# One reordering of three engines' steps, and the attention values laid out by GpSimd, in a fused cross-attention and fp4 FFN kernel

**Profiler page.** The page is one execution under the profiler, slowest core; times in us unless marked ns, Lnnn a source line. Parts: engine busy times, 40 slices in busy tenths (PEclk is TensorE's granted clock), DMA queues, the critical chain, the costliest instruction groups (busy, mean ns, idle before and its releaser), DMA issues.

```text
span 295.5 us, 9425 instructions
## 1 busy us (share of the span) xinstructions
PE 252.0 (85%) x3331; PEld 192.4 (65%) x3331; DVE 245.5 (83%) x610; ACT 228.4 (77%) x490; POOL 183.5 (62%) x368
## 2 busy tenths in 40 slices
PE   0699787889999999999999998999999999975897
PEld 0697665556666666666666666666666666754786
DVE  5364857899999999999999999999999999866651
ACT  2316686999999999999999998999999998863320
POOL 5633545577676666666666666766666675566431
PEclk9999995999999999999999999999999999999999
DMA  4994000000000000000000000000000000000000
GB/s 134 320 333 144 3 3 2 0 2 0 3 21 3 18 2 21 3 18 2 21 3 19 2 21 2 20 0 22 3 18 2 20 4 18 2 20 1 21 18 20
DMA packets 11582, 9.55 MB, mean 32 GB/s; under 512 B 720, under 2 KB 10768, under 8 KB 11536
## 3 DMA queue, kind: packets, MB, share of 16 engines
q1 hardware_dynamic: 11536, 8.95, 10.2%
HBM read 6.85 MB, written 2.10 MB: 30 GB/s over the span
## 4 chain that ended last, share of the span: by engine, by line
POOL 28%; issue 27%; PE 23%; ACT 11%; DVE 8%; DMA 1%; POOLq 1%; SPq 0%; DVEq 0%; ACTq 0%
POOL gq L319 10%; PE s_ps L707 7%; POOL ln_pow L362 7%; PE gate_ps L796 7%; ACT g_abs L460 5%; POOL ln_var L358 5%; ACT q_rows L381 3%; PE up_ps L731 3%; DVE ln_stats L669 2%; POOL ln_slope L370 2%; PE rows_ps L697 2%; DVE ln_mv L675 2%; POOL g_scaled L334 1%; PE s_ps L736 1%; DMA bias_col<-in_L_xattn_b_dram 1%
## 5 line engine op out<-in xcount | busy, mean ns | idle before, releaser
L707 PEld LDWEIGHTS s_ps<-k_rows,q_rows 26*128 26x128 f32 x512 | 34.7, 191 | 27.1 <-ACT k_rows L381 19.6
L697 PE MATMUL rows_ps<-ident_f,q_split 128*128 128x128 f32 x256 | 41.5, 286 | 8.5 <-POOL q_split L327 8.5
L707 PE MATMUL s_ps<-k_rows,q_rows 26*128 26x128 f32 x512 | 43.8, 290 | 5.3 <-DVE neg_max L578 1.5
L334 POOL TENSOR_TENSOR g_scaled<-g_in,g_inv 128x480 f32<-128x480 f32 x34 | 34.1, 1004 | 18.7 <-DVE g_inv L543 18.5
L634 DVE TENSOR_REDUCE neg_max<-s_ps 128x8 f32<-128x1024 f32 x32 | 39.2, 1225 | 7.6 <-PE s_ps L707 7.6
L578 DVE TENSOR_REDUCE neg_max<-s_ps 128x8 f32<-128x1024 f32 x32 | 39.0, 1219 | 6.7 <-PE s_ps L707 6.7
L711 PE MATMUL st_ps<-qm_rows,k_rows 28*128 28x128 f32 x512 | 42.9, 285 | 0.0
L319 POOL TENSOR_TENSOR gq<-g_grid,g_scale 128x480 f32<-128x480 bf16 x34 | 34.1, 1003 | 6.3 <-DVE g_grid L551 6.3
L358 POOL TENSOR_TENSOR ln_var<-ln_mv,eps 128x2 f32<-128x2 f32 x37 | 15.5, 418 | 36.0 <-DVE ln_mv L675 34.0
L723 PE MATMUL o_ps<-probs,v_pad 128*32 128x128 f32 x1024 | 35.4, 280 | 2.1 <-ACT probs L393 2.0
L697 PEld LDWEIGHTS rows_ps<-ident_f,q_split 128*128 128x128 f32 x256 | 29.1, 144 | 10.6 <-issue 8.5
(11 more groups left out here) (95 smaller groups left out, 630.4 us busy)
## 6 DMA issues: line engine op xcount, KB each, us to landing
kv_all<-in_ctx_dram SPq DMA_DIRECT2D x1, 3072.0 KB, 20.3
out_dram<-x_all SPq DMA_DIRECT2D x16, 128.0 KB, 1.8
kv_all<-in_ctx_dram SPq DMA_DIRECT2D x1, 768.0 KB, 7.1
x_all<-in_x_dram SPq DMA_DIRECT2D x1, 384.0 KB, 4.9
kv_all<-in_ctx_dram SPq DMA_DIRECT2D x1, 256.0 KB, 3.5
w_raw<-in_L_ffn_w_down_dram SPq DMA_DIRECT2D x1, 176.0 KB, 4.1
x_all<-in_x_dram SPq DMA_DIRECT2D x1, 128.0 KB, 2.1
w_raw<-in_L_ffn_w_gate_dram SPq DMA_DIRECT2D x1, 128.0 KB, 3.3
```

Of the source, the lines that this page charges most:

```text
L334: nc.gpsimd.tensor_tensor(blocks(g_scaled[:, :]), blocks(g_in[:, :]), each_block(g_inv[:, :]), ALU.mult).then_inc(grid_vec[G_SCALED], 1)
L697: last = nc.tensor.transpose(rows_ps[:, i, :], src[:, 4 * i:4 * i + 4].rearrange("p h s d -> p (h s d)").bitcast(F32), ident_f[:, :])
L707: last_s = nc.tensor.matmul(s_ps[:, e, i, :], q_rows[at, n % 2, i, :], k_rows[at, n % 3, i, :], start=True, stop=True)
```

**Old kernel.**

| what | value |
|---|---|
| median time | 299.6 us |
| the profiled execution: time, span | 297.29 us, 295.5 us |
| PE busy | 252.0 us (85%) |
| DVE busy | 245.5 us (83%) |
| ACT busy | 228.4 us (77%) |
| POOL busy | 183.5 us (62%) |
| granted TensorE clock, mean | 0.988 |

**Task.**

```python
# x: (32, 128, 128) f32, ctx: (32, 128, 256) f32; 16 heads of 8; w_gate, w_up: (352, 128), w_down: (128, 352)
k_mem, v_mem = split(ctx, 2, axis=2)
Q = split_heads(layernorm(x)) * 8 ** -0.5
logits = einsum('bhqd,bhkd->bhqk', Q, split_heads(k_mem)) + b, masked beyond seq_len
x = x + merge_heads(softmax(logits) @ split_heads(v_mem))

def fp4_quant_dequant(x):              # per block of 16
    scale = maximum(max(abs(xb)) / 6.0, 1e-12)
    return _GRID[searchsorted(_MID, abs(xb / scale))] * sign(xb) * scale
def fp4_linear(x, w):
    return einsum('bsk,nk->bsn', fp4_quant_dequant(x), fp4_quant_dequant(w))

y = layernorm(x)
h = silu(fp4_linear(y, w_gate)) * fp4_linear(y, w_up)
x = x + fp4_linear(h, w_down)
```

**Change tried.** On PE the second product group (c = 1) and the transposes of the attention output now come ahead of the gq transposes. On ACT the first group's exponential comes ahead of the gq copy and tanh ahead of the k rows copy, and the two value copies are gone; POOL does them in one operation, after k's low part and ahead of the residual add, for which `v_pad` has a row of 160 per group of four heads, so that one strided view reaches all places. On DVE the first norm's statistics and aggregation and the output add move from around the block maxima of the grid to behind the attention normalization, and the second norm's statistics come ahead of the fp4 shift; its aggregation stays behind the shift.

```diff
-        v_pad = sb("v_pad", [P, 2, H, 32], F32)
+        v_pad = sb("v_pad", [P, 2, PC, 160], F32)
...
-            return v_pad[:, o].rearrange("p (i e c) w -> p i e c w", e=2, c=CH)
+            return v_pad[:, o].rearrange("p i (e x w) -> p i e x w", e=2, x=5)[:, :, :, 0:3:2, :]
...
 # gpsimd: k_split low part, then
+                n = t
+                if here(n):
+                    if n == 0:
+                        pool.wait_ge(vec_const, VEC_CONSTANTS)
+                    if n in FIRST_OF:
+                        pool.wait_ge(kv_loaded[FIRST_OF[n]], 16)
+                    wait(pool, pv_done, n - 1)
+                    copy(v_places(n % 2)[:, :, :, :, 0:DH],
+                         kv_all[:, n, U:2 * U].rearrange("p (i e c d) -> p i e c d", i=PC, e=2, c=CH)).then_inc(v_laid, 1)
...
 # scalar: o_cols copy, then
                 n = t
                 if here(n):
+                    wait(act, st_done[0], n + 1)
                     wait(act, pv_done, n - 1)
-                    v = kv_all[:, n, U:2 * U].rearrange("p (i e c d) -> p i e c d", e=2, c=CH, d=DH)
-                    copy(v_places(n % 2)[:, :, 0, :, 0:DH], v[:, :, 0])
-                    copy(v_places(n % 2)[:, :, 1, :, 16:16 + DH], v[:, :, 1]).then_inc(v_laid, 1)
+                    nc.scalar.activation(probs[:, n % 2, 0], st_ps[...], ACT.Exp).then_inc(exp_done[0], 1)
 # gq_t copy
-                n = t
-                if here(n):
-                    wait(act, st_done[0], n + 1)
-                    wait(act, pv_done, n - 1)
-                    nc.scalar.activation(probs[:, n % 2, 0], st_ps[...], ACT.Exp).then_inc(exp_done[0], 1)
 # q_rows copy, g_abs
+                n = t - 3        # tanh (th)
 # k_rows copy
-                n = t - 3        # tanh (th)
...
 # vector: maxima 0, g_in (F_H)
-                n = t + 4        # bn_stats(ln1_stats)
-                n = t - 6        # x_all += down_ps
 # G_AMAX
-                n = t + 4        # bn_aggr(ln_mv LN1)
 # G_SCALE, G_INV, maxima 1, o_inv, NM_H, o_norm, NM_L
+                n = t + 4        # bn_stats(ln1_stats)
+                n = t - 6        # x_all += down_ps
+                n = t + 4        # bn_aggr(ln_mv LN1)
-                n = t - 2        # G_SHIFTED
                 n = t - 1        # bn_stats(ln2_stats)
+                n = t - 2        # G_SHIFTED
                 n = t - 1        # bn_aggr(ln_mv LN2)
...
 # weigh
-                                                    v_pad[:, p, 4 * i + 2 * e + c, :], probs[:, p, c, e * PC + i, :],
+                                                    v_pad[:, p, i, 64 * e + 32 * c:64 * e + 32 * c + 32], probs[:, p, c, e * PC + i, :],
...
 # tensor: scores_and_turned(n, m, 0), qm turn, down product, weigh, then
+                scores_and_turned(n, m, 1)
+                # o_ps transposes (o_turned)
                 # gq transposes (gq_turned)
-                scores_and_turned(n, m, 1)
-                # o_ps transposes (o_turned)
                 # q turn, gate product, k turn, up product
```

More of the change, by code:

```diff
@@ L197, in cross_attention_fp4_ffn @@
         stored = sem("stored")
-        CONSTANTS, VEC_CONSTANTS = 16, 6
+        CONSTANTS, VEC_CONSTANTS = 16, 4
         block = stack.enter_context(nc.Block())
@@ L424, in step @@
                 if here(n):
+                    wait(act, st_done[0], n + 1)
                     wait(act, pv_done, n - 1)
-                    v = kv_all[:, n, U:2 * U].rearrange("p (i e c d) -> p i e c d", e=2, c=CH, d=DH)
-                    copy(v_places(n % 2)[:, :, 0, :, 0:DH], v[:, :, 0])
-                    copy(v_places(n % 2)[:, :, 1, :, 16:16 + DH], v[:, :, 1]).then_inc(v_laid, 1)
+                    nc.scalar.activation(probs[:, n % 2, 0], st_ps[:, :, :, :].rearrange("p e i q -> p (e i) q"), ACT.Exp).then_inc(exp_done[0], 1)
                 if t == 2:
@@ L443, in step @@
                     copy(gq_t[:, :, :].rearrange("p c s -> p (c s)"), gq_ps).then_inc(gq_kept, 1)
-                n = t
-                if here(n):
-                    wait(act, st_done[0], n + 1)
-                    wait(act, pv_done, n - 1)
-                    nc.scalar.activation(probs[:, n % 2, 0], st_ps[:, :, :, :].rearrange("p e i q -> p (e i) q"), ACT.Exp).then_inc(exp_done[0], 1)
                 n = t + 2
@@ L460, in step @@
                     nc.scalar.activation(g_abs[:, :], g_scaled[:, :], ACT.Abs, scale=ROUND_FACTOR).then_inc(grid_abs, 1)
+                n = t - 3
+                if here(n):
+                    wait(act, gate_done, n + 1)
+                    wait(act, ffn_vec[F_GATE], n)
+                    nc.scalar.activation(th[:, :], gate_ps[:, 0:I], ACT.Tanh, scale=0.5).then_inc(tanh_done, 1)
                 n = t + 2
@@ L466, in step @@
                     copy(k_rows[:, n % 3], rows_ps[:, :, :]).then_inc(k_kept, 1)
-                n = t - 3
[L468 to L472, removed]
                 if t == 0:
@@ L500, in _ @@
             for o in range(2):
-                nc.vector.memset(v_places(o)[:, :, 0, :, DH], 1.0).then_inc(vec_const, 1)
-                nc.vector.memset(v_places(o)[:, :, 1, :, 16 + DH], 1.0).then_inc(vec_const, 1)
+                nc.vector.memset(v_places(o)[:, :, :, :, DH], 1.0).then_inc(vec_const, 1)
             def masks():
@@ L586, in step @@
                     nc.vector.scalar_tensor_tensor(g_in[:, U:G], gated[:, :], 0.5, up_ps[:, 0:I], ALU.mult, ALU.mult).then_inc(ffn_vec[F_H], 1)
-                n = t + 4
[L588 to L593, removed]
-                n = t - 6
[L595 to L599, removed]
                 if t == -2:
@@ L660, in step @@
                     w_step(G_SCALED)
-                n = t - 2
-                if in_grid(n):
-                    grid(n, G_SHIFTED)
+                n = t + 4
+                if here(n):
+                    if n in FIRST_OF:
+                        dve.wait_ge(x_loaded[FIRST_OF[n]], 16)
+                    wait(dve, ln1_vec[LN_AGGR], n)
+                    nc.vector.bn_stats(ln1_stats[:, :], x_all[:, n, :]).then_inc(ln1_vec[LN_STATS], 1)
+                n = t - 6
+                if here(n):
+                    wait(dve, down_done, n + 1)
+                    wait(dve, up_done, upto(n + H_LAG + 1))
+                    nc.vector.tensor_tensor(x_all[:, n, :], down_ps, x_all[:, n, :], ALU.add).then_inc(out_vec, 1)
+                n = t + 4
+                if here(n):
+                    if n == 0:
+                        dve.wait_ge(pool_const, CONSTANTS)
+                    wait(dve, ln1_vec[LN_STATS], n + 1)
+                    wait(dve, shift_pool, n)
+                    nc.vector.bn_aggr(ln_mv[:, LN1, :], ln1_stats[:, :]).then_inc(ln1_vec[LN_AGGR], 1)
+                if t == -4:
+                    masks()
                 n = t - 1
@@ L669, in step @@
                     nc.vector.bn_stats(ln2_stats[:, :], x_all[:, n, :]).then_inc(res_vec[LN2_STATS], 1)
+                n = t - 2
+                if in_grid(n):
+                    grid(n, G_SHIFTED)
                 n = t - 1
@@ L777, in step @@
                     keep_warm(8)
+                n, m = t + 1, t
+                if here(n):
+                    wait(pe, max_vec[MAX0], n + 1)
+                if here(m):
+                    wait(pe, qm_kept, m + 1)
+                    wait(pe, exp_done[1], m)
+                scores_and_turned(n, m, 1)
+                if -1 <= t < 2:
+                    keep_busy(10)
+                n = t - 1
+                if here(n):
+                    wait(pe, o_kept, n + 1)
+                    for c in range(CH):
+                        last = nc.tensor.transpose(o_ps[:, 1, c * P:(c + 1) * P], o_cols[:, c * P:(c + 1) * P], ident_f[:, :])
+                    last.then_inc(o_turned, 1)
                 if t == 2:
```

**Predicted.** The prediction took no engine to fill the 7.48 us step alone, a circle through gq bounding it and POOL limiting next; 0.13 us a step over 34 steps, 4.4 us, took 299.6 to 295.2 us, range 291.0 to 299.6.

**Effect.** The kernel now needs 3.7% less time.

The kernel takes 288.3 us after the change (median of 4 runs, 286.45 to 292.5) against 299.02 us before (median of 4): a ratio of 0.963, 95% interval 0.960 to 0.966. The ratio leaves out the slow run of 292.5 us, in which TensorE's mean granted clock was 0.971, against 0.994 to 1.000 in the other three.

A forecast was written before the change was run, and what follows sets the result against it.

The forecast's parts named there:

- the wait that it named on VectorE: On VectorE ahead of the fp4 shift: waiting for ScalarE's absolute values, 4.1 us over 21 steps, 0.20 us a step.
- The 0.20 us wait should go: VectorE's wait ahead of the fp4 shift should vanish, as three small operations and the second norm's statistics fill that time.
- the bound of about 0.2 us that was put on VectorE's side: Upper end of the forecast gain of 0.13 to 0.2 us a step, from VectorE's wait for the absolute values.
- What limits it next is POOL, which leaves 0.15 us: GpSimd's waits of 1.93 us a step, less 0.3, about 1.3 and some 0.15, were to leave 0.15 us gain.
- hand-overs: On GpSimd: some 0.15 us a step that can't be squeezed, taken off the remaining about 0.3 us.
- the other two waits: GpSimd's waits for the inverse scales, 0.50 us a step, and for o_norm, 0.35 us a step.
- Over 34 steps: The whole kernel: 0.13 us a step counted over 34 steps, 4.4 us, taking 299.6 to 295.2 us.
- ACT loses the value copies: On ScalarE: one of the ways the change was said to cut the circle; no size of its own given.
- The circle through gq: Step of 7.48 us: gq, transposes, second product group, exponential, q rows, absolute values, shift, norm statistics, norm arithmetic, gq again.
- the two cuts: Second product group no longer behind the gq transposes, so its exponential starts earlier; ScalarE without value copies; no separate sizes.
- The danger named: GpSimd's value layout at 0.6 us or more: norm circle 0.3 us later, step about 7.6 us, kernel about 304 us.

**Why the prediction was right in its direction and wrong in its size.**

The prediction was 295.2 us with a range of 291.0 to 299.6; 288.3 us was measured. The sign was right, and so was the wait that it named on VectorE. It forecast 4.4 us and 10.7 us came. The step that failed is the one that took GpSimd for the next limit and so allowed 0.13 us a step; 0.30 us a step was measured, and VectorE paces the step.

**The main cause.** The gain is two reorderings that only work together: TensorE makes the second product group ahead of the gq transposes (with its exponential earlier on ScalarE), and VectorE has three independent operations (first norm's statistics and aggregation, output add) between the attention normalization and the shift. The kernel before took 299.0 us at 7.48 us a step. With the first alone (VectorE's order put back, the values still with GpSimd) it took 298.3 us at 7.57 us a step, as VectorE waited 0.33 us a step for GpSimd's residual add. With the second alone it took 300.9 us at 7.54 us a step, as VectorE waited 0.33 us a step for the second product group, which stood behind gq. With both it took 288.3 us at 7.18 us a step, and with both but the second norm's statistics left behind the shift 289.0 us at 7.17 us. TensorE's mean granted clock doesn't explain it: at 0.988 in both, the kernel before took 297.2 to 298.6 us and this last one 287.8 and 288.2 us. TensorE's and ScalarE's orders were only ever changed together; with both put back, the chain of one step runs through TensorE's second product group and not through ScalarE.

**"The 0.20 us wait should go": right, but undersized.** It went. In VectorE's starts it was worth more than its row said. From the start of the last operation ahead of the wait to the next start it was 166.88 - 166.50 = 0.38 us before and is 160.97 - 160.88 = 0.09 us now, so removing it gave 0.29 us. The idle column counts from the end of an operation, while VectorE, not held up, starts the next one about 0.09 us before that end. This term was mis-sized: the bound of about 0.2 us that was put on VectorE's side.

**The rest of VectorE's step nets out to zero.** Gained, in starts: 0.20 us over the shift, the second norm's statistics and its aggregation, up to the start of the fp4 grid operation (shift 0.64 instead of 0.75 us, and the aggregation no longer directly behind its own statistics), 0.12 us from the block maxima to the second maxima (scale operation 0.18 instead of 0.39 us, partly given back as it now waits directly for the maxima's result), 0.07 us at the second maxima and behind. Lost: 0.18 us between g_in and the block maxima, where the filler had hidden a wait for a result of its own; 0.11 us at the cast; 0.05 us for the filler in its new place, as the second norm's statistics behind it (161.53) start only when GpSimd's residual add has ended (161.50); 0.04 us at the grid. Sum 0.39 - 0.38. With the 0.29 us that is the 0.30 us of the step.

**"What limits it next is POOL, which leaves 0.15 us": wrong.** This step set the predicted time. Of the 1.93 us a step that GpSimd (POOL) waited before, it took 0.3 us for the value layout, about 1.3 us for what the wait for the aggregation would become, and 0.15 us for hand-overs; this last term was an estimate that no row gave, and it let the other two waits go. Measured, the wait for the aggregation is 23.3 / 21 = 1.11 us, as the shift inside it lasts 0.64 us instead of 0.75 and starts before the statistics have ended. The other two shrank from 0.85 to 0.25 us and didn't go. So 1.36 us stand in place of 1.45, and the same sum gives 1.93 - 0.30 - 1.36 = 0.27 us, about the 0.30 us of the step. The value layout's estimate of 0.3 us was right (298 ns). And GpSimd isn't the limit: with the value layout taken off it again the step is 7.17 us instead of 7.18. What paces the step is VectorE, which runs its operations one behind the other and waits for another engine for 0.8 us in all between 100 and 250 us. That is read from the trace; no run made VectorE's own work shorter.

**"Over 34 steps": the wrong count, and nothing for the filling.** Of the 31 distances between the second norm's aggregations, the 27 behind the first four give 8.0 us. A further 3.3 us came in the first four, 33.4 us before and 30.1 us now, of which an estimated 1.7 us go with TensorE's clock (granted 0.51 from 45 to 52 us in the kernel before, 1.00 now). Filling and clock stood in no term of the prediction. What lies outside the first and the last aggregation gave 2.4 us back. That 34 times 0.30 us, 10.2 us, comes near the measured 10.7 us is chance.

**"ACT loses the value copies": true, and worth nothing.** With the values laid out by ScalarE again the kernel took 286.1 us, no slower than 288.3.

**The circle through gq was right, but cutting it was only half.** The prediction took the two cuts as two helps for one wait. The runs show three waits on VectorE that lie in parallel, each of 0.20 to 0.33 us a step on average: for the absolute values (0.20 us before), for the residual add (0.33 us when VectorE's order alone is the old one) and for the second product group (0.33 us when VectorE's order alone is new). Curing one uncovers the next, so neither half brought anything.

**The danger named** was a value layout of 0.6 us or more and about 304 us. It cost 0.30 us, half of that.

**What to carry to other kernels.**

When an in-order engine paces a pipeline, list what it would wait for next once the visible wait is gone: here two reorderings were each worth nothing alone (298.3 and 300.9 us, against 298.6 us for the kernel before beside them) and 10.7 us together, so a trial of one at a time would have thrown both away. Put independent operations into the round trip to another engine rather than behind an own result, and size a wait from start to start, with and without it, not by the idle column. Before moving work from one engine to another, test whether that engine paces anything: the value move changed the step by 0.01 us.

**What the runs showed of the hardware.**

An operation of VectorE and one of GpSimd that overlap can lengthen each other; in the cases below the one that started second came out longer. In the kernel with VectorE's old order and TensorE's new one, the shift (two inputs in SBUF) began at 157.22 and the residual add at 157.27; the add took 0.92 us instead of 0.46 and ended 0.31 us behind the shift's end. In the kernel before, the add went first (166.66 to 167.11) and the shift took 0.75 us instead of 0.64. By the Trainium skill's page "SBUF — State Buffer", section "Who interferes with whom", a VectorE instruction with two SBUF inputs contends with a GpSimd instruction that reads SBUF, and the one that issues second is blocked until the first ends. The traces agree on the order. The one that was held up ends somewhat sooner behind the other's end than it takes alone: the add 0.31 us behind it against 0.46 alone, the shift 0.52 us against 0.64.

The scale operation (`TENSOR_SCALAR`, 128x30), with one input, is lengthened in the same way. Its rows of the kernel before and then of the kernel after, from the view of the tile (times: shortest/median/longest ns):

```profile
L541 DVE TENSOR_SCALAR g_scale<-g_inv x34: 181/389/399, 41.3 to 285.4; 128x30 f32<-128x30 f32 x34
```

```profile
L543 DVE TENSOR_SCALAR g_scale<-g_inv x34: 181/182/247, 42.4 to 276.7; 128x30 f32<-128x30 f32 x34
```

Before, it started at 164.09 inside GpSimd's q_split subtraction (163.99 to 164.45) and ended at 164.48; after, it starts at 158.68, 0.10 us ahead of that subtraction. The cast of the maxima (`CAST`, 128x16) overlaps GpSimd's k_split in both kernels and ends 0.04 us behind it in both. It starts 0.21 us behind k_split's start before (166.12 against 165.91) and 0.11 us now (160.39 against 160.28), and so went from 0.28 to 0.39 us; in the kernel before with VectorE's new order alone it starts behind k_split's end and takes 0.14 us. These collisions moved rather than vanished. So they are part of the balance above, and no run took them all away to price them alone.
